# The first stretch of a one-core decoder kernel: load order, and the steps of four sequences placed ahead of the other twelve

**Trace summary.** How to read it: one execution, slowest core, us unless ns; L and a number is a source line. 1 busy time by engine, 2 the same in 40 slices (tenths; PEclk the granted TensorE clock), 3 DMA queues, 4 the chain that set the end, 5 groups by cost and what they waited for, 6 DMA issues and landing times.

```text
span 762.9 us, 21787 instructions
## 1 busy us (share of the span) xinstructions
PE 688.1 (90%) x8604; PEld 456.5 (60%) x8604; DVE 593.7 (78%) x1456; ACT 416.5 (55%) x884; POOL 315.4 (41%) x513
## 2 busy tenths in 40 slices
PE   4899999988999984579999999999999999999995
PEld 4356655556666663236666646766666666666673
DVE  7868999986999995888997754577777777777765
ACT  2476656433444441537787776666656656566630
POOL 5256656663544542323655203433333333333231
PEclk9999999999999997679999999999999999999998
DMA  8200000000000000000000000000000000000000
GB/s 262 76 2 3 2 3 3 2 2 2 3 2 2 3 2 1 1 1 3 3 3 3 3 2 2 1 4 5 6 4 5 4 4 5 6 4 5 5 8 8
DMA packets 8648, 8.86 MB, mean 12 GB/s; under 512 B 1186, under 2 KB 7266, under 8 KB 8420
## 3 DMA queue, kind: packets, MB, share of 16 engines
q1 hardware_dynamic: 8548, 7.47, 3.2%
HBM read 6.42 MB, written 1.05 MB: 10 GB/s over the span
## 4 chain that ended last, share of the span: by engine, by line
PE 64%; DVE 27%; issue 5%; ACT 2%; POOL 1%; DMA 0%; SPq 0%; ACTq 0%; POOLq 0%; DVEq 0%
PE M L279 18%; PE sA L279 17%; PE OB L279 15%; PE sB L279 8%; DVE mx L1475 5%; DVE big L1445 4%; PE M L647 3%; DVE rden L1409 2%; DVE xn_all L1317 2%; DVE mm_hl L1482 2%; DVE fitr L1463 2%; PE M L724 1%; DVE big L1547 1%; DVE hmax L1550 1%; DVE mm_hl L1483 1%
## 5 line engine op out<-in xcount | busy, mean ns | idle before, releaser
L884 ACT ACTIVATE probs<-sB 128x1024 f32<-128x1024 f32 x64 | 65.8, 1028 | 44.7 <-PE sB L279 43.8
L1475 DVE TENSOR_REDUCE mx<-sA 128x8 f32<-128x1024 f32 x64 | 78.1, 1220 | 14.5 <-PE sA L279 13.6
L1107 POOL TENSOR_SCALAR rs<-mom 128x1 f32<-128x1 f32 (+1 forms) x100 | 19.6, 196 | 155.9 <-DVE mom L1314 150.3
L1242 POOL TENSOR_TENSOR big<-big,lr 128x512 f32<-128x512 f32 x48 | 48.7, 1044 | 66.7 <-ACT lr L1006 66.7
L279 PE MATMUL sA<-zz,qk 32*128 32x512 f32 x256 | 73.3, 643 | 0.1
L279 PE MATMUL sB<-zz,qk 32*128 32x512 f32 x256 | 73.3, 645 | 0.0
L279 PE MATMUL M<-lwkv,xcT 128*128 128x512 f32 x128 | 65.8, 614 | 0.0
L1111 POOL TENSOR_TENSOR rs<-rs,halves 128x1 f32<-128x1 f32 (+1 forms) x100 | 58.2, 582 | 8.3
L279 PE MATMUL OB<-probs,vz 128*32 128x128 f32 x1536 | 54.4, 284 | 4.0 <-DVE oT L1413 2.4
L866 ACT ACTIVATE probs<-big 128x1024 f32<-128x1024 f32 x32 | 33.7, 1054 | 34.8 <-DVE big L1445 34.8
L279 PE MATMUL OB<-probs,izero 128*32 128x128 f32 x1536 | 51.9, 276 | 0.0
(11 more groups left out here) (291 smaller groups left out, 1839.6 us busy)
## 6 DMA issues: line engine op xcount, KB each, us to landing
x_res<-x_dram SPq DMA_DIRECT2D x4, 256.0 KB, 4.0
wide_sb<-wide_in_dram SPq DMA_DIRECT2D x1, 1024.0 KB, 5.9
out_dram<-x_res SPq DMA_DIRECT2D x16, 64.0 KB, 1.5
lwkv<-l_wkv_dram SPq DMA_DIRECT2D x1, 512.0 KB
sqx_sb<-sq_x_dram SPq DMA_DIRECT2D x1, 384.0 KB, 6.5
rope_sb<-rope_in_dram SPq DMA_DIRECT2D x1, 320.0 KB, 8.7
sqd_sb<-sq_d_dram SPq DMA_DIRECT2D x1, 256.0 KB
lwq<-l_wq_dram SPq DMA_DIRECT2D x1, 256.0 KB
```

Of the source, the lines that this page charges most:

```text
L884: a(half_of(probs_of(ph, c), u), sB[:, :].rearrange("p (h t) -> p h t", t=T), ACT.Exp, scale=SCALE)\
L1242: p.tensor_tensor(qkn[n % 2][:, k, :].rearrange("p (h e) -> p h e", e=LD), qkr[n % 2][:, k, :].rearrange("p (h e) -> p h e", e=LD), spanne ...
L1475: v.tensor_reduce(mx[hf][:, :], sA[:, :].rearrange("p (h t) -> p h t", t=T), AX.X, ALU.max)\
```

**Timings so far.**

| | us |
|---|---|
| median of 3 executions | 765.55 (764.54 to 770.51) |
| the profiled execution | 764.66 |
| its span in the trace | 762.9 |
| TensorE busy | 688.1 (90%) |
| VectorE busy | 593.7 (78%) |
| ScalarE busy | 416.5 (55%) |
| GpSimd busy | 315.4 (41%) |

**Reference program.**

```python
x = x + _L0_attn_ref(_layernorm(x, axis=-1), ...)
# in _L0_attn_ref: H = 16 heads of HD = 8
g = x @ Wg.T + bg
v = x @ Wv.T + bv
dot = jnp.einsum('bhid,bhjd->bhij', g, g)
nrm = jnp.linalg.norm(g, axis=-1)
corr = dot / (nrm[..., :, None] * nrm[..., None, :] + 1e-08)
...
out = jnp.einsum('bhij,bhjd->bhid', attn, v)
return out @ Wo.T + bo
```

**Modification.** The second quarter of the rows is loaded right behind the first and the identity matrix; the other first inputs follow it. The first four sequences go through all steps of the prologue ahead of the other twelve: logarithm, exponential and the lengths are split into a part of 64 columns and one of 192. ScalarE normalises the third and fourth group, with a bias that GpSimd makes in two more operations. The bias of the projection is added by TensorE as a second product of one row per sequence, and VectorE only clips. Scaling of ghat for the third and fourth group moves into the first attention (u = -1 and 1), and so does the quantising of the third weight (u = -2). GpSimd clears vz and gz after the first group is done. The 16 and 9 unread products of the prologue are gone, and of the four times 3 those at u = -6 and -5. The waits that go with this are adapted.

```diff
                   .then_inc(s_(f"in_x{j}"), 16)
                 if j == 0:
                     sp.dma_start(ident[:, :], ident_in).then_inc(s_("in_a"), 16)
+                elif j == 1:
                     sp.dma_start(sqa_sb[:, :, :], sq_a).then_inc(s_("in_a"), 16)
                     sp.dma_start(col_sb[:, :], cols).then_inc(s_("in_a"), 16)
+                    sp.dma_start(head_sb[:, :], head_in).then_inc(s_("in_a"), 16)
                     sp.dma_start(rowa_sb[:, :, :], rows_a).then_inc(s_("in_a"), 16)
-            sp.dma_start(head_sb[:, :], head_in).then_inc(s_("in_a"), 16)
             sp.dma_start(identb[:, :], identb_in).then_inc(s_("in_b"), 16)
...
             def prologue():
                 pe.wait_ge(s_("in_a"), IN_A)
-                for j in range(5):
-                    if j < 4:
-                        pe_until.wait_ge("p_xn", j + 1)
-                        pe_until.wait_ge("p_xnT", j - 1)
-                        for k in range(4):
-                            last = transpose(M[j % 2][:, k * T:(k + 1) * T], xn_all[:, 4 * j + k, :], ident[:, :])
-                        last.then_inc(s_("p_T"), 1)
-                    if j > 0:
-                        pe_until.wait_ge("p_xnT", j)
-                        for k in range(4):
-                            last = put((halfA + halfB)[j - 1][:, k * D:(k + 1) * D], xnT[:, 4 * j - 4 + k, :], SQ["a0_g"])
-                        last.then_inc(s_("p_g"), 1)
+
+                def turned(j):
+                    pe_until.wait_ge("p_xn", min(j + 1, 2))
+                    pe_until.wait_ge("p_xa", j - 1)
+                    pe_until.wait_ge("p_xnT", j - 1)
+                    for k in range(4):
+                        last = transpose(M[j % 2][:, k * T:(k + 1) * T], xn_all[:, 4 * j + k, :], ident[:, :])
+                    last.then_inc(s_("p_T"), 1)
+
+                def projected(j):
+                    pe_until.wait_ge("p_xnT", j + 1)
+                    for k in range(4):
+                        dst = (halfA + halfB)[j][:, k * D:(k + 1) * D]
+                        put(dst, xnT[:, 4 * j + k, :], SQ["a0_g"], stop=False)
+                        last = put(dst, ones[0:1, :], ROW["a0_bg"][0:1, :], start=False)
+                    last.then_inc(s_("p_g"), 1)
+
+                turned(0)
+                projected(0)
+                turned(1)
+                turned(2)
+                projected(1)
+                turned(3)
+                projected(2)
+                projected(3)
                 pe_until.wait_ge("p_bv", 1)
                 put(OB[:, 0:D], bvcol[:, :], SQ["a0_o"]).then_inc(s_("p_bo"), 1)
-                pe.wait_ge(s_("in_b"), IN_B)
-                unread(16)
-                pe_until.wait_ge("p_nn", 1)
-                unread(9)
 
...
                 else:
+                    pe_until.wait_ge("w_q", 2)
                     pe_until.wait_ge("w_sb", 1)
                     for c in range(CH):
                         m = LAST if c == CH - 1 else 128
...
+                pe_until.wait_ge("p_lrow", 2 if c < 4 else 4)
                 pe_until.wait_ge("p_ghat", c // 4 + 1)
...
                 for u in range(-8, NU + 6):
-                    if -8 < u < -3:
+                    if u in (-7, -4):
                         unread(3)
...
             def prologue():
                 nc.scalar.preload_act_table_set("natural_log_exp_and_others")
                 act.wait_ge(s_("in_a"), IN_A)
-                for j in range(4):
+
+                def turned(j):
                     act_until.wait_ge("p_T", j + 1)
                     a(xnT[:, 4 * j:4 * j + 4, :], M[j % 2][:, :].rearrange("p (k t) -> p k t", k=4), ACT.Copy)\
                         .then_inc(s_("p_xnT"), 1)
-                for j in range(4):
+
+                def normalised(j):
+                    act_until.wait_ge("p_rs", j + 1)
+                    for b in range(4 * j, 4 * j + 4):
+                        last = a(xn_all[:, b, :], x_res[:, b, :], ACT.Identity, scale=rs[:, b, 1:2], bias=rs[:, b, 0:1])
+                    last.then_inc(s_("p_xa"), 1)
+
+                def squares(j):
                     act_until.wait_ge("p_gc", j + 1)
                     act_until.wait_ge("p_n2", j - 1)
                     a(sqr[j % 2][:, :], ghat[:, 4 * j:4 * j + 4, :].rearrange("p b d -> p (b d)"), ACT.Square)\
                         .then_inc(s_("p_sq"), 1)
+
+                def roots(i, part):
+                    act_until.wait_ge("p_nn", i + 1)
+                    a(nt1[:, part], n2[:, part], ACT.Ln).then_inc(s_("p_ln"), 1)
+                    act_until.wait_ge("p_ln", 2 * i + 1)
+                    a(rlen[:, part], nt1[:, part], ACT.Exp, scale=-0.5).then_inc(s_("p_ln"), 1)
+
+                turned(0)
+                normalised(2)
+                squares(0)
+                normalised(3)
+                turned(1)
+                roots(0, slice(0, 64))
+                turned(2)
+                squares(1)
+                turned(3)
+                squares(2)
+                squares(3)
                 a(sc[:, 0:2], col_sb[:, COLS.index("clip_x"):COLS.index("clip_x") + 2], ACT.Exp, scale=-1.0)\
                     .then_inc(s_("clip_exp"), 1)
-                act_until.wait_ge("p_nn", 1)
-                a(nt1[:, :], n2[:, :], ACT.Ln).then_inc(s_("p_ln"), 1)
-                act_until.wait_ge("p_ln", 1)
-                a(rlen[:, :], nt1[:, :], ACT.Exp, scale=-0.5).then_inc(s_("p_ln"), 1)
+                roots(1, slice(64, 4 * 64))
                 nc.scalar.preload_act_table_set("exp_and_others")
 
...
                             act_until.wait_ge("p_ghat", c // 4 + 1)
+                            act_until.wait_ge("pool_clear", 9)
                             act_until.wait_ge("a_Y", c - 1)
...
             def prologue():
                 p.memset(halves[:, :], -0.5).then_inc(s_("halves"), 1)
-                for t in vz:
-                    p.memset(t[:, :, :], 0.0).then_inc(s_("pool_clear"), 1)
                 p.memset(lrow[:, :, :, :], 0.0).then_inc(s_("pool_clear"), 1)
-                for j in range(4):
-                    if j == 0:
-                        pool_until.wait_ge("halves", 1)
-                    rstd("p_mom", "p_rs", j + 1, mom[:, 4 * j:4 * j + 4, 1],
-                         (rs[:, 4 * j:4 * j + 4, 0], rs[:, 4 * j:4 * j + 4, 1]))
-                pool_until.wait_ge("p_gc", 4)
-                for t in gz:
-                    p.memset(t[:, :, :], 0.0).then_inc(s_("pool_clear"), 1)
-                pool_until.wait_ge("pool_clear", 7)
+                pool_until.wait_ge("pool_clear", 1)
                 for k in range(2):
                     other = lrow[:, k, :, :].rearrange("p b (g r) -> p (b g) r", r=32)[:, :, 0:8]\
                         .rearrange("p n (i s) -> p n i s", s=2)[:, :, :, 1 - k]
                     p.memset(other, 1.0).then_inc(s_("pool_clear"), 1)
+                pool_until.wait_ge("halves", 1)
+                for j in range(4):
+                    var, rst = rs[:, 4 * j:4 * j + 4, 0], rs[:, 4 * j:4 * j + 4, 1]
+                    if j < 2:
+                        rstd("p_mom", "p_rs", j + 1, mom[:, 4 * j:4 * j + 4, 1], (var, rst))
+                    else:
+                        rstd("p_mom", "pool_chain", j + 1, mom[:, 4 * j:4 * j + 4, 1], (var, rst))
+                        chained[0] += 1
+                        pool_until.wait_ge("pool_chain", chained[0])
+                        link(p.tensor_tensor(var, mom[:, 4 * j:4 * j + 4, 0], rst, ALU.mult))
+                        p.tensor_scalar(var, var, -1.0, 0.0, ALU.mult, ALU.add).then_inc(s_("p_rs"), 1)
+                pool_until.wait_ge("p_ghat", 1)
+                for t in gz + vz:
+                    p.memset(t[:, :, :], 0.0).then_inc(s_("pool_clear"), 1)
                 pool.wait_ge(s_("in_a"), IN_A)
 
             def first_attention():
...
+                            pool_until.wait_ge("p_xa", 2)
                             p.tensor_tensor(x_res[:, c, :], x_res[:, c, :], bo2[:, :], ALU.add).then_inc(s_("a_bo"), 1)
...
 
-                for j in range(4):
+
+                def row_moments(j):
                     dve.wait_ge(s_(f"in_x{j}"), 16)
...
                     for k in range(4):
                         last = v.bn_aggr(mom[:, 4 * j + k, :], stats[:, 4 * j + k, :])
                     last.then_inc(s_("p_mom"), 1)
-                    if j:
-                        normalised(j - 1)
-                normalised(3)
-                dve.wait_ge(s_("in_a"), IN_A)
-                v.tensor_scalar(bvcol[:, :], ones[:, :], COL["a0_bv"], None, ALU.mult).then_inc(s_("p_bv"), 1)
-                for j in range(4):
+
+                def clipped(j):
                     dve_until.wait_ge("p_g", j + 1)
-                    part = ghat[:, 4 * j:4 * j + 4, :]
-                    link(v.tensor_tensor(part, (halfA + halfB)[j].rearrange("p (k d) -> p k d", k=4),
-                                         repeated(ROW["a0_bg"], 4), ALU.add))
```

(72 more changed lines are left out.)

**Forecast.** Until the first attention VectorE was taken as the bound, relieved by about 6 us; but the TensorE-ScalarE chain, 23.1 us plus 2.4, 2 x 0.4 and 1.28, gave 27.6 against 27.37: 765.5 us, no measurable change, range 761.5 to 770.

**Outcome.** New time over old: 1.0236, so slower.

| | before | changed |
|---|---|---|
| median, us | 765.23 (764.54 to 770.51, 4 runs) | 784.48 (782.92 to 785.23, 4 runs) |
| profiled execution, us | 764.66 | 785.23 |
| its span, us | 762.9 | 783.5 |
| TensorE busy, us | 688.1 | 705.9 |
| VectorE busy, us | 593.7 | 591.8 |

The ratio is 1.0236, with a 95% interval from 1.0205 to 1.0268: the changed kernel is 2.4% slower. Forecast was no change.

A forecast was written before the change was run, and what follows sets the result against it.

The forecast's parts named there:

- a group of four projections with the bias products takes 2.0 us, and 3.8 us for the first: TensorE's prologue: four projections plus bias products take 2.0 us per group, 3.8 us for the first.
- Behind the last projection the sum: Prologue's end: clip, square, sum and bound 2.4 us, logarithm and exponential 2 x 0.4, table load 1.28; copy at 27.6 us.
- the change is worth what it moves the first copy: Start of attention: ScalarE's first abT write, 27.37 us before; every step u follows at a fixed distance.
- ScalarE reaches the copy only behind its whole prologue: ScalarE's prologue: second logarithm, exponential and table load precede the first abT and hang on TensorE; 27.6 us against 27.37.
- 18 us was estimated: Prologue: the first four sequences would be ready at 18 us.
- the second group's projections start at 16.0 us: TensorE's prologue: second group starts at 16.0 us, its copy waiting behind ScalarE's normalising; if that is late, 2 to 4 us come off.
- the weights and the scalings moved into the attention fit into VectorE's gaps: First attention: the weights, cut by a third, and the moved scalings fit into VectorE's gaps there.
- the strongest way to slower: TensorE idles some 5 us before attention, clock falls to 0.50, four steps' 1.5 us of products double: about 772 us.

**Why the prediction was wrong, and what made the kernel slower.**

The main cause is the form of the bias product on TensorE. The change adds the bias as a product of one row behind each of 16 projections of 128 rows, so that the form changes with every one of 32 products. Each product then starts 0.72 us after the last; the same number of products in one form start 0.43 us apart at TensorE's slow rate and 0.22 us at its fast one. Put alone into the kernel before, the alternating bias products made it 782.3 us, a ratio of 1.0218 (1.0183 to 1.0252) or 16.6 us; taken out of the changed kernel, they gave back 13.0 of its 19 us (771.5 us). With the bias product written as 128 rows by the identity, same number and order, ScalarE's first copy of the attention's operands (abT) came at 29.8 us in place of 42.2.

The second cause is the unread products that the change took out. Without them, and with the bias on VectorE, TensorE waited 5.5 us for that copy and then did the first steps at a granted clock of 0.50, 1.2 GHz: 3.96 us a step in place of 2.68. Put back, they gave 5.4 us (from 771.5 to 766.1 us, where the executions of each kernel lay at 770.1 to 772.2 and 763.7 to 771.5 us). In the changed kernel TensorE reached the attention at the slow rate as well, after a wait of 2.7 us; with the alternating products kept, the unread products made the steps fast again and gave nothing in all (784.4 us), as they themselves stood in the way. So the two losses do not simply add.

Point by point:

- That a group of four projections with the bias products takes 2.0 us, and 3.8 us for the first: this is the step that failed. It took 5.6 to 5.9 us for every group, 23.0 us in all where 9.8 were reckoned. Two things were missed. The estimate took TensorE to be fast from the second group on, and it stayed slow: 32 products at 0.43 us make 13.8 us, 4.0 more. And it took the one-row product to cost what a projection costs, which is true where four of a kind follow each other (2.07 and 2.08 us for four), but left out the 0.3 us of each change between them: the other 9.2 us. With the 128-row form TensorE was fast at 17 us and, after a slow spell from 18 to 21 us, to the end of the prologue, so the alternation itself goes with the slow rate. Behind the last projection the sum was about right: 4.5 us were reckoned to the copy, and 4.8 us were measured (37.4 to 42.19 us); so the copy came at 42.19 us where the sum gave 27.6.
- That the change is worth what it moves the first copy, as every later step follows at a fixed distance: half right. That copy moved by 14.8 us and the span by 20.6 us (the median by 19.3). The rest is the slow rate behind it (4.5 us) and the attention itself (1.7 us, below), less 0.4 us further on.
- That ScalarE reaches the copy only behind its whole prologue, with the second logarithm, the exponential and the table load: right. By the traces it is why finishing four sequences early bought nothing, with one thing to add: TensorE too takes its work in order. The first four sequences' rows were ready at 21.4 us in the changed kernel (18 us was estimated; it was 18.3 us with the bias on VectorE). TensorE transposed the first of them at 37.9 us, behind all projections, and the copy began right behind the table load, at 42.19 us. With the bias on VectorE TensorE was done with that at 22.7 us and the copy began at 28.31 us, again right behind the table load and still 0.9 us later than before. No run moved the copy ahead of ScalarE's other work.
- That the second group's projections start at 16.0 us: 19.21 us in the changed kernel, 16.11 us with the bias on VectorE. The first group held them up.
- That the weights and the scalings moved into the attention fit into VectorE's gaps: not quite. From VectorE's first work on the attention's sums (prod) to its sixteenth it takes 116.5 to 117.0 us in all kernels that have this part, 114.9 us in the two that don't. In the kernel with the bias on VectorE and the unread products back, the moved quantising holds VectorE from 43.33 to 46.6 us, ahead of the second prod; two of its operations take 1.06 us each there, against 0.34 at their old place. Which of the moved parts makes the 1.7 us was not tried.
- That the strongest way to slower is TensorE idling 5 us, its clock falling, and a time of 772 us: this happened, and where it stood alone, with the bias on VectorE, the kernel took 771.5 us. The mechanism was right; that the number came out so near is in part luck. Four steps at the slow rate were reckoned to cost 6 us; three steps were slow and cost 4.5 us, and 0.9 us of a later copy and the 1.7 us of the attention, neither of them in that sum, made up for it. It was given a chance of 0.04 for all that is slower by over 1%, which was too low.

The Trainium skill has a rule that bears on the step that failed, in TensorEngine Tiling (Array Packing), Tiling Modes: changing the tiling mode, and not just the tile, drains TensorE. The trace fits it: 0.72 us from product to product against 0.43, and 0.3 us a change when the products were grouped. That a product of one row runs in another mode than one of 128 rows is a reading, as no run shows the mode. The Trainium skill's TensorE: Matmul & The Clock Gate, in its Part 1: The HAM clock gate, has the throttled state as the default, which activity releases. The trace agrees where TensorE waited 5.50 us and came back at a granted clock of 0.50. It does not where the products alternated: TensorE shows as busy there for 10.00 us of 10, and the slow rate stayed.

What the reordering is worth without these two: 766.1 us against 765.5, a ratio of 1.0024 (1.0003 to 1.0045), so nothing is gained. In that kernel's trace the first copy comes 1.3 us later than before and the sixteenth prod 2.9 us later. Two normalisations less on VectorE and the earlier load bought nothing, because ScalarE's own chain ends with the table load at 28.2 us; the copy then waits another 0.45 us for TensorE, which is held by the unread products.

**What to carry to other kernels.**

Here a product of one row was cheap only among its like: put products of one form together, or give a small operand 128 rows (here the identity and the row that was already held in all partitions), before trading a VectorE addition for it. An early start of one part is worth nothing while the engine that must pick it up still has the other parts queued ahead of it. Products that nobody reads may be what keeps TensorE's clock: see what rate the next work gets before they go.

**What the runs showed of the hardware.**

- The granted clock can read full where TensorE is not. The changed kernel's windows:

```profile
20.00:30.00 10.00, 10.00 (x31) 7.17 (x30) 1.94 (x5) 1.19 (x3) 3.49 (x6) 1.00 0.38 128
30.00:40.00 10.00, 9.78 (x28) 6.46 (x28) 3.78 (x7) 1.35 (x3) 0.00 (x0) 1.00 0.01 2
40.00:50.00 10.00, 6.81 (x31) 2.02 (x30) 7.71 (x17) 4.21 (x7) 2.28 (x2) 1.00 0.00 0
```

  The clock is given as 1.00 throughout, while the four products of a step took 2.08 us in place of 1.13. The kernel before has 1.00 there as well while four projections took 1.91 us in place of 1.0. The durations tell the rate, and the column is to be trusted only beside them.
- TensorE shows as busy for 10.00 us of 10 (20 to 30 us) while it works on alternating products, and it stayed slow from 19.21 to 38 us with hardly a gap. The transposes between the groups tell the rate without the changes of form. In the changed kernel four of them took 1.11 us, in the kernel before 0.60 us at the fast rate:

```profile
25.00 1.11 PE L303 MATMUL M<-ident,xn_all 128*128 128x128 f32 x4
```

```profile
15.98 0.60 PE L300 MATMUL M<-ident,xn_all 128*128 128x128 f32 x4
```

  In the kernel before, with the bias products put in, 25 products of one form behind them were followed by the fast rate.
- A change of form between products cost 0.3 us at the slow rate and 0.2 us at the fast one, read where four of a kind stood together (2.01 us from set to set against 1.7, and 1.08 against 0.88).
- The same VectorE operation on 352 columns took 0.34 us behind the prologue and 1.06 us in the attention. In the traces GpSimd was idle beside it at the old place, and at the new one it worked on 512 columns (two operations of 1.13 us, at 61.59 and 62.68 us in the changed kernel, where VectorE's two began at 61.86 and 62.95 us). Whether that is why was not tried.
